# LSTM with a spiking recurrence: seeds of the next chunk multiplied in other steps, and the tanh of g ahead of that of i

### Which function is being tuned?

```python
# layer 0, for each of 1024 steps; h and c are 2 x 256
a = x_t @ Wx + b + prev_h @ Wh
i, f, o = sigmoid(a[:, :H]), sigmoid(a[:, H:2*H]), sigmoid(a[:, 2*H:3*H])
g = tanh(a[:, 3*H:])
next_c = f * prev_c + i * g
next_h = o * tanh(next_c)
# y = x + h
# layer 1, for each step
ut = alpha * (ut - st) + (1 - alpha) * (y_t @ W.T + st @ V_without_diagonal)
st = (ut - 1 > 0)
# out = y + st
```

### What was edited?

The gate o is computed as g is, with weights stationary (64 columns of weights in place of g's 32), so its tanh takes 2 columns of each half and writes the tile that h is made from; the DVE transpose of o is gone. ACT takes g before i. The seeds of the next chunk are multiplied into a bank of their own, one gate after each of the steps 2, 3, 4 and 6. ACT copies those of f and i to SBUF, DVE transposes those of g and o there, and at the end of the chunk ACT copies all four into the gates' banks. The product of y shares that bank; its transpose moves from the spike step of step 0 to a place between scan and h in step 1. Steps without a seed get one product of zeros on PE ahead of the spike step's product. The DVE loop holds 6 chunks instead of 1, the ACT loop 4; the PE loop now ends with a chunk. In the setup the halving of `Wh` is split between DVE and ACT, and POOL computes `decay` of slot 0 earlier than its `drive`.

```diff
-F, I, O, G = (g * HID for g in range(GATES))
-ORDER = [1, 0, 2, 3]
...
-EARLY = 2
...
+EARLY = 1
...
+G_COLS, O_COLS = 32, 64
+WARM_UPS, WARM_SEEDS, WARM_COLS = 24, 6, 512
+SEED_F, SEED_I, SEED_G, SEED_O, PRODUCT_Y = 2, 3, 4, 6, 0
+DVE_CHUNKS, ACT_CHUNKS = 6, 4
...
+        def product_unit(ps, right, w, gate, width, cols):
             for m in range(HALVES):
                 for k in range(HALVES):
-                    for at in range(0, 128, G_COLS):
-                        lo = G + 128 * m + at
-                        last = nc.tensor.matmul(g_ps[at:at + G_COLS, m, cols], w[:, k, lo:lo + G_COLS], right(k),
+                    for at in range(0, 128, width):
+                        lo = gate + 128 * m + at
...
+        def pe_next_seeds(pe, s, t0, first=False):
+            def multiply(gate, signal):
+                def columns(a, j):
+                    if gate in (F, I):
+                        return a[:, gate + HB * j:gate + HB * (j + 1)]
+                    return a[:, gate:gate + HID].rearrange("p (k n) -> p k n", k=HALVES)[:, :, C * j:C * (j + 1)]
+                for j in range(GROUPS):
+                    nc.tensor.matmul(seed_ps[C * j:C * j + ROWS, 0:HB], ones_bf[:, :], columns(bias_bf, j),
+                                     start=True, stop=False, skip_group_check=True)
+                for k in range(HALVES):
+                    for j in range(GROUPS):
+                        last = nc.tensor.matmul(seed_ps[C * j:C * j + ROWS, 0:HB], x_seed[:, k, :],
+                                                columns(wx_sb[:, k], j), start=False, stop=k == HALVES - 1,
+                                                skip_group_check=True)
+                last.then_inc(signal, STEPS)
+            if s == SEED_F:
+                pe.wait_ge(x_in, 2 * t0 + 32)
+                if not first:
+                    pe.wait_ge(wy_ready, t0)
+                multiply(F, f_multiplied)
+            if s == SEED_I:
+                pe.wait_ge(f_kept, t0 + STEPS)
+                multiply(I, i_multiplied)
+            if s == SEED_G:
+                pe.wait_ge(i_kept, t0 + STEPS)
+                multiply(G, g_multiplied)
+            if s == SEED_O:
+                pe.wait_ge(g_turned, t0 + STEPS)
+                multiply(O, seeded)
+        def pe_zeros(n):
+            for i in range(n):
+                nc.tensor.matmul(rec_ps[0:C, :], idle_bf[:, 0:C], idle_bf[:, :], start=True, stop=True,
+                                 skip_group_check=True)
+        def pe_y(pe, t0):
+            pe.wait_ge(y_ready, t0)
...
-        def pe_step(pe, lstm, spiking, more, t0, s):
-            t = t0 + s
-            if lstm:
-                pe.wait_ge(h_ready, t + 1)
-                at = BATCH * s
-                product(f_ps, ROWS, lambda k: h_left(s, k, at), wh_sb, False, F).then_inc(f_summed, 1)
-                product(i_ps, ROWS, lambda k: h_left(s, k, at), wh_sb, False, I).then_inc(i_summed, 1)
-                product_g(lambda k: h_of(s)[:, k, :], wh_sb, slice(at, at + BATCH)).then_inc(g_summed, 1)
-                product(o_ps, ROWS, lambda k: h_left(s, k, at), wh_sb, False, O).then_inc(o_summed, 1)
-            if spiking and s == 0:
-                pe.wait_ge(y_ready, t)
-                product(wy_ps, ROWS, lambda k: y_new[:, k, :], wt_sb, True).then_inc(wy_summed, STEPS)
-            if spiking:
-                pe_rec(pe, s, t - LAG)
-            if lstm and more and s == STEPS - 1:
-                pe_seed(pe, t0 + STEPS, t + 1)
-        def pe_chunk(pe, lstm, spiking, more, t0, steps):
-            for s in steps:
-                pe_step(pe, lstm, spiking, more, t0, s)
...
+        def pe_rec(pe, s, vv, zeros=0):
             pe.wait_ge(s_ready, vv + 1 + EARLY)
+            pe_zeros(zeros)
...
+        def pe_lstm(pe, t0, s, halved=False):
+            t, at = t0 + s, BATCH * s
+            pe.wait_ge(h_ready, t + 1)
+            for ps, gate, summed, ready, n, was_set in ((f_ps, F, f_summed, fg_halved, 1, f_set),
+                                                        (i_ps, I, i_summed, io_halved, 1, i_set)):
+                if halved:
+                    pe.wait_ge(ready, n)
+                elif s == 0:
+                    pe.wait_ge(was_set, t0)
+                product(ps, ROWS, lambda k: h_left(s, k, at), wh_sb, False, gate).then_inc(summed, 1)
+            for ps, gate, width, summed, ready, n, was_set in (
+                    (g_ps, G, G_COLS, g_summed, fg_halved, 2, g_set),
+                    (o_ps, O, O_COLS, o_summed, io_halved, 2, o_set)):
+                if halved:
+                    pe.wait_ge(ready, n)
+                elif s == 0:
+                    pe.wait_ge(was_set, t0)
+                product_unit(ps, lambda k: h_of(s)[:, k, :], wh_sb, gate, width,
+                             slice(at, at + BATCH)).then_inc(summed, 1)
...
+        def dve_turn(dve, unit, multiplied, turned, count):
+            dve.wait_ge(multiplied, count)
+            nc.vector.transpose(unit[:, :, :].rearrange("p k r -> p (k r)"),
+                                seed_ps[:, 0:HALVES * C]).then_inc(turned, STEPS)
...
-        def dve_lstm(dve, s, t, spiking):
-            gate_o = ot[:, :].rearrange("p (k r) -> p k r", r=C)[:, :, BATCH * s:BATCH * (s + 1)]
+        def dve_lstm(dve, s, t0, spiking):
+            t = t0 + s
+            gate_o = by_half(to[:, :])
...
+            if spiking and s == 0:
+                dve.wait_ge(y_ready, t)
...
+            if spiking and s == PRODUCT_Y + 1:
+                dve_wy(dve, t0)
+            if s == SEED_G + 1:
+                dve_turn(dve, g_next, g_multiplied, g_turned, t0 + STEPS)
+            if s == SEED_O + 1:
+                dve_turn(dve, o_next, seeded, o_turned, t0 + 2 * STEPS)
             dve.wait_ge(o_ready, t + 1)
-            nc.vector.transpose(ot[:, :], o_rows).then_inc(h_parts, 1)
-            if spiking and s == 0:
-                dve.wait_ge(y_ready, t)
-            dve.wait_ge(h_parts, 2 * (t + 1))
+            dve.wait_ge(tanh_ready, t + 1)
...
+                for step, multiplied, kept_in, kept in ((SEED_F, f_multiplied, f_next, f_kept),
+                                                        (SEED_I, i_multiplied, i_next, i_kept)):
+                    if s == step + 1:
+                        act.wait_ge(multiplied, t0 + STEPS)
+                        nc.scalar.activation(kept_in[:, :], seed_ps[:, 0:HB], ACT.Copy).then_inc(kept, STEPS)
...
+                act.wait_ge(g_summed, t + 1)
+                nc.scalar.activation(by_half(scan_mul[:, :, 2]), g_ps[:, :, BATCH * s:BATCH * (s + 1)],
+                                     ACT.Tanh).then_inc(scan_parts, 1)
                 act.wait_ge(it_ready, t + 1)
                 nc.scalar.activation(by_half(scan_add[:, :, 1]), batch_rows(it_ps),
                                      ACT.Tanh, scale=0.5).then_inc(scan_parts, 1)
-                act.wait_ge(g_summed, t + 1)
-                nc.scalar.activation(by_half(scan_mul[:, :, 2]), g_ps[:, :, BATCH * s:BATCH * (s + 1)],
-                                     ACT.Tanh).then_inc(scan_parts, 1)
                 act.wait_ge(o_summed, t + 1)
-                nc.scalar.activation(o_rows, o_ps[:, 0:HB], ACT.Tanh, scale=0.5).then_inc(o_ready, 1)
+                nc.scalar.activation(by_half(to[:, :]), o_ps[:, :, BATCH * s:BATCH * (s + 1)], ACT.Tanh,
+                                     scale=0.5).then_inc(o_ready, 1)
                 act.wait_ge(c_ready, t + 1)
-                nc.scalar.activation(c_tanh, scan[:, :, 2], ACT.Tanh, scale=0.5).then_inc(h_parts, 1)
-        def pool_drive(pool, slot, vv):
+                nc.scalar.activation(c_tanh, scan[:, :, 2], ACT.Tanh, scale=0.5).then_inc(tanh_ready, 1)
+            act.wait_ge(f_kept, t0 + STEPS)
+            nc.scalar.activation(f_ps[:, 0:HB], f_next[:, :], ACT.Copy).then_inc(f_set, STEPS)
+            act.wait_ge(i_kept, t0 + STEPS)
+            nc.scalar.activation(i_ps[:, 0:HB], i_next[:, :], ACT.Copy).then_inc(i_set, STEPS)
+            act.wait_ge(g_turned, t0 + STEPS)
+            nc.scalar.activation(g_ps, g_next[:, :, 0:ROWS], ACT.Copy).then_inc(g_set, STEPS)
+            act.wait_ge(o_turned, t0 + STEPS)
+            act.wait_ge(o_ready, t0 + STEPS)
+            nc.scalar.activation(o_ps, o_next[:, :, 0:ROWS], ACT.Copy).then_inc(o_set, STEPS)
...
-            with chunk_loop(mybir.EngineType.Activation, 0) as t0:
-                act_chunk(act, t0)
+            act.wait_ge(wh_in, 16)
+            for gate in (I, O):
+                nc.scalar.activation(wh_sb[:, :, gate:gate + HID], wh_sb[:, :, gate:gate + HID], ACT.Copy,
+                                     scale=0.5).then_inc(io_halved, 1)
+            with chunk_loop(mybir.EngineType.Activation, 0, ACT_CHUNKS) as t0:
+                for n in range(ACT_CHUNKS):
+                    act_chunk(act, t0 + STEPS * n)
...
-            with chunk_loop(mybir.EngineType.DVE, 2 * STEPS) as t0:
```

(170 more changed lines are left out.)

2 lines of the change are left out of this document (added).

### Where does the old version spend its time?

How to read it: one execution, slowest core, us unless ns; L and a number is a source line. 1 busy time by engine, 2 the same in 40 slices (tenths; PEclk the granted TensorE clock), 3 DMA queues, 4 the chain that set the end, 5 groups by cost and what they waited for, 6 DMA issues and landing times.

```text
span 2118.3 us, 258504 instructions
## 1 busy us (share of the span) xinstructions
PE 1608.3 (76%) x113228; PEld 1430.8 (68%) x113228; DVE 1774.0 (84%) x10524; ACT 744.5 (35%) x5122; POOL 559.4 (26%) x2575
## 2 busy tenths in 40 slices
PE   6777777777777777777777777777777777777776
PEld 5666666666666666666666666666666666666665
DVE  5888888888888888888888888888888888888886
ACT  2333333333333333333333333333333333333332
POOL 2222222222222222222222222222222222222222
PEclk7999999999999999999999999999999999999998
DMA  2000000000000000000000000000000000000000
GB/s 74 3 3 3 3 3 3 4 3 3 3 3 3 3 3 3 3 3 4 3 3 3 3 3 3 3 3 3 3 4 3 3 3 3 3 3 3 3 3 4
DMA packets 56722, 10.25 MB, mean 5 GB/s; under 512 B 55712, under 2 KB 55840, under 8 KB 56448
## 3 DMA queue, kind: packets, MB, share of 16 engines
q1 hardware_dynamic: 56160, 9.46, 2.4%
q10 hardware_dynamic: 544, 0.53, 0.1%
HBM read 7.87 MB, written 2.10 MB: 5 GB/s over the span
## 4 chain that ended last, share of the span: by engine, by line
DVE 70%; ACT 15%; issue 12%; PE 2%; DVEq 1%; DMA 0%; ACTq 0%; POOLq 0%; POOL 0%
DVE ft_ps L259 13%; DVE ot L272 10%; DVE rec L242 10%; DVE ft_ps L266 9%; DVE u L248 8%; ACT scan_add L339 6%; DVE c_half L284 5%; ACT tf L336 5%; DVE unit_ps L259 4%; DVE h_pad L278 3%; DVE spikes L251 3%; ACT scan_mul L342 3%; DVE scan_add L262 2%; DVE wy L237 1%; ACT ft_ps L347 1%
## 5 line engine op out<-in xcount | busy, mean ns | idle before, releaser
L172 PE MATMUL f_ps<-wh_sb,h_pad 128*16 128x64 f32 x16384 | 430.2, 223 | 492.0 <-DVE h_pad L278 488.6
L172 PEld LDWEIGHTS f_ps<-wh_sb,h_pad 128*16 128x16 f32 x16384 | 251.0, 96 | 660.1 <-DVE h_pad L278 656.4
L336 ACT ACTIVATE tf<-ft_ps 128x4 f32<-128x4 f32 x1024 | 178.2, 174 | 1224.8 <-DVE ft_ps L259 1224.8
L351 POOL TENSOR_TENSOR decay<-u,a_unit 128x4 f32<-128x4 f32 x1024 | 205.5, 201 | 1254.6 <-DVE u L248 1239.6
L182 PE MATMUL g_ps<-h_pad,wh_sb 128*32 128x2 f32 x32768 | 465.8, 173 | 1.1 <-issue 1.1
L172 PE MATMUL o_ps<-wh_sb,h_pad 128*16 128x64 f32 x16384 | 457.8, 222 | 0.9 <-issue 0.9
L172 PE MATMUL rec_ps<-v_sb,spikes 128*2 128x64 f32 x16416 | 451.3, 220 | 6.4 <-DVE spikes L251 6.4
L182 PEld LDWEIGHTS g_ps<-h_pad,wh_sb 128*32 128x32 f32 x32768 | 431.8, 112 | 3.6 <-issue 3.6
L172 PE MATMUL i_ps<-wh_sb,h_pad 128*16 128x64 f32 x16384 | 420.5, 220 | 2.2 <-issue 2.2
L259 DVE STREAM_TRANSPOSE ft_ps<-f_ps 128x64 f32<-128x64 f32 x1024 | 271.8, 265 | 48.7 <-PE f_ps L172 48.0
L172 PEld LDWEIGHTS rec_ps<-v_sb,spikes 128*2 128x2 f32 x16416 | 299.6, 85 | 8.7 <-DVE spikes L251 8.7
(11 more groups left out here) (79 smaller groups left out, 1737.8 us busy)
## 6 DMA issues: line engine op xcount, KB each, us to landing
x_seed<-x SPq DMA_DIRECT2D x128, 16.0 KB, 1.6
x_res<-x SPq DMA_DIRECT2D x128, 16.0 KB, 1.6
out<-out_unit SPq DMA_DIRECT2D x128, 16.0 KB, 1.4
wx_sb<-wx SPq DMA_DIRECT2D x1, 1024.0 KB, 6.5
wh_sb<-wh SPq DMA_DIRECT2D x1, 1024.0 KB, 8.6
bias_sb<-bias ACTq DMA_DIRECT2D x1, 384.0 KB, 4.2
wt_sb<-wt SPq DMA_DIRECT2D x1, 256.0 KB, 8.7
v_sb<-v SPq DMA_DIRECT2D x1, 256.0 KB, 9.3
```

What stands on the lines that cost most here:

```text
L172: last = nc.tensor.matmul(ps[C * j:C * j + rows, 0:HB], left(k), w[:, k, lo:lo + HB], start=start and k == 0, stop=k == HALVES - 1, skip_g ...
L336: nc.scalar.activation(by_half(tf[:, :]), batch_rows(ft_ps), ACT.Tanh, scale=0.5).then_inc(forget_parts, 1)
L351: nc.gpsimd.tensor_tensor(decay[:, :], u[:, :], a_unit[:, :], ALU.mult).then_inc(decay_ready, 1)
```

### What were the times without the change?

| what | before |
|---|---|
| median of 3 runs | 2121.4 us (2120.6 to 2122.27) |
| the profiled execution: its own time, its span | 2120.12 us, 2118.3 us |
| busy: PE, weight loads, DVE, ACT, POOL | 1608.3, 1430.8, 1774.0, 744.5, 559.4 us |
| granted TensorE clock, mean | 0.987 of full speed |
| chain that ended last | DVE 70%, ACT 15%, issue 12%, PE 2% |

### What did the forecast say?

The recurrence through DVE and ACT, with DVE in program order, was taken as the bound: 8 steps of 1.84 plus 0.35 is 15.07 us a chunk against 16.16, saving 137 us over 126 chunks, setup perhaps 2; 1982 us, range 1950 to 2030.

### Faster or slower?

The kernel now needs 54.9% more time.

The changed kernel takes 3285.38 us (median of 4 runs, 3284.78 to 3286.05) against 2121.0 us before: a ratio of 1.549, 95% interval 1.5463 to 1.5517. The forecast was 1982 us, in a range of 1950 to 2030.

What follows compares the result with a forecast made beforehand.

Steps and rivals of the forecast that it cites:

- its spare time: PE in an ordinary step: busy 1.39 of 1.94 us, then waiting for h; seeds were to fill its idle time in four steps.
- The floor of 1.84 us for a step: Ordinary step: falls from 1.94 to 1.84 us, as one traced step did; DVE's own order allows no step below that.
- the cell's tanh would take the transpose's place: After the scan: o's transpose, 0.24 us, gives way to the cell's tanh, 0.17 us; saves a few hundredths after hand-overs.
- g ahead of i: ACT's tanh order: g taken in the gap while DVE transposes i, removing 0.07 us from the chain of a step.
- The chunk's edge: Step across the chunk's edge: falls from 2.43 us to an ordinary step plus about 0.1 us for h's second write.
- branches and copies: Per chunk: loop branches and the final copies of the seeds add about 0.1 us.
- The slower end: ACT's copies or PE's extra work delay f's product 0.4 us in each of 1024 steps: about 2390 us; slower, chance 0.05.

### Why was the prediction wrong?

**The main cause.** The changed kernel is slow because o's product, turned to stationary weights with 2 streamed columns, leaves TensorE at its lower clock in this loop: 0.503 of full speed instead of 0.987, with PE busy for 3270.5 of 3283.0 us. Neither the seeds nor the order of the tanhs, which the title names, is the cause. With o's product, tanh and transpose put back and all else as changed, the clock was 0.992 and the time 2110.31 us. With o changed alone in the kernel before, the clock was 0.645 and the time 2957.14 us. With o as changed and two products of zeros added to every step, the clock was 0.986 and the time 2353.51 us. Of the 1164 us that the change lost (3285.38 less 2121.0), at least 932 (3285.38 less 2353.51) are thus the clock's, since the zeros that brought it back are work of their own. Why this product leaves the clock low is not shown.

**The step that failed.** The forecast of 1982 us read that PE is busy for 1.39 of the 1.94 us of a step and waits for h, and took its spare time as given: the sum had no term for o's new product and none for the clock. Both were needed. At the full clock the product, 16 loads of 64 columns in the trace, takes 0.56 us of PE against 0.23 before; at the lower clock it takes 0.96. The Trainium skill, page "TensorE: Matmul & The Clock Gate", section "LDWEIGHTS (loading the stationary operand)", says that a load's time goes with its columns; the trace of the changed kernel, at the lower clock, agrees in direction (o's loads of 64 columns take a mean of 222 ns, g's of 32 take 156 ns).

**The floor of 1.84 us for a step.** The forecast let every step fall from 1.94 to 1.84 us. That was read from a step in which PE ran ahead and g came early, and held to be DVE's own order. With o's new product it is not reached even at the full clock: there the step took 2.07 to 2.11 us, against 1.94 before. 1024 such steps make 2120 to 2160 us, an estimate, so at the full clock too the change would have gained nothing. The transpose of o is gone, 0.24 us on DVE, but ACT's tanh of o waits for the longer product, and the tanh of the cell stands behind it; DVE waited 0.39 us for it ahead of h (with o changed alone in the kernel before). The forecast checked that the cell's tanh would take the transpose's place, and not when o's product would be summed.

**g ahead of i.** The prediction took 0.07 us a step from it, on the ground that g's product ends some 0.3 us before the piece that its tanh adds to the chain. But g had to be ready well ahead of i, and was not: in the kernel before, g's product ends at 1007.55, and the 0.10 us that its tanh starts behind such an end would put it level with i's tanh, which starts at 1007.65. With o put back in the changed kernel, g's tanh started 0.10 us behind the end of its product (1001.46 to 1001.56), when i's transpose had ended as well (1001.53), and i's tanh then stood 0.07 us behind g's: the two had changed places, and the scan still came 0.76 us after f's transpose began.

**The chunk's edge.** The forecast let the step across the edge fall from 2.43 us to an ordinary step and 0.1, and gave 0.1 a chunk to branches and copies. With o put back, the seeds multiplied in other steps and DVE's loop branching once in six chunks, that step took 2.06 to 2.08 us in five chunks of six (in one, f's transposes stand at 1011.01 and 1013.07), as forecast. In the sixth, where DVE's loop branches, it took 2.74 (1026.91 to 1029.65), with a pause of DVE of 0.61, and in two others one step was 0.2 to 0.3 longer. So the quick chunks took 15.90 us, but six in a row 96.70, which is 0.2 a chunk more, against 97.05 in the kernel before. That is a gain of 0.06 us a chunk, or 7 us of the 10.5 of the whole run. What the edge gave went to the other steps as well: the ordinary ones took 1.97 us instead of 1.94 or 1.95, and two with a transpose of wy or g 0.02 and 0.10 more than that; the first of these two had taken 1.84. Part of the 0.03 may be that run's own: its h stands behind two waits, and starts 0.06 us after the end of o's transpose (1002.26 to 1002.32), where it was 0.03.

**The slower end.** It was given 0.05, at 2390 us, through ACT's copies, zeros, seeds or a branch ahead of f's product. PE's work did come to stand in front of f's product, but not for those reasons. ACT and its copies have 0% of the chain of waits after the change. Zeros and seeds lie on it once PE sets the pace, with 3% and, for the seeds, 7% + 1%; yet with two zeros in every step the kernel was 932 us faster, and with one in every step, which left the clock at 0.502, 267 us slower. The loss came from the product that the forecast had counted as a gain.

**What stays open.** What in o's new product keeps the clock down, its loads of 64 columns or the few columns streamed, is not shown, nor why one product of zeros in a step does not bring the clock back and two do. The same product with loads of 32 columns did not settle it: that kernel's instruction loads rose from 0.25 to 18.86 MB, and PE stood still for 1526 us (4417.23 us in all, clock 0.502).

### What carries over to other kernels?

A product that is turned round to save a transpose has to be priced by its own rows on PE, loads included, and its end set against the instruction that waits for it; spare time of PE in the old kernel is not the spare time of the new one. When a loop of small products gets slower, look at the granted clock first: here a PE that was 100% busy sat at the lower level for a whole run, and the old form of one product, or even a filler, was worth more than all savings in the schedule. Before an engine's loop grows, see that its instructions still stay loaded: the queues of instruction loads on the profile's page tell it. And judge a loop that branches once in six chunks by six chunks: one of them alone showed a gain of 0.26 us where the mean was 0.06.

### What did the runs show of the hardware that was not expected?

- The full clock was withheld from an engine that the profile shows without a pause: 0.50 in steps with PE busy for 3.03 of 3.03 us, for more than 3200 us. The Trainium skill, page "TensorE: Matmul & The Clock Gate", Part 1, says that the clock is halved by default and that activity releases it. If activity is the busy time of the profile, the trace does not bear that out: an engine busy throughout stayed at the lower level, and the kernel before, busy for 1.39 of 1.94 us, held 1.00. That two more products of zeros brought the clock back agrees with it; what the chip counts as activity no run here shows.
- More work was less time: 13 further products of zeros in each chunk took 932 us off, with the clock at 0.986; 5 further ones added 267 us, with the clock at 0.502.
- At the full clock a load and product with 64 columns of weights, as the trace records them, took 35 ns (0.56 us for 16), one with 32 columns 12 ns (0.38 us for 32, the start of g's product to that of o's, 1012.47 to 1012.85): three times as much for twice the columns.
- 64 more products in the PE loop of a chunk raised the instruction loads from 0.25 to 18.86 MB and put pauses of 1.25 and 1.60 us into single steps. With DVE's loop at six chunks a second queue of instruction loads moved 1.06 MB against 0.03, and DVE paused 0.61 us at that loop's branch (with o put back).
